# A decoder layer on eight cores: query, key, value, scores and energies in plain fp32 in place of three rounded passes, w_up loaded early, gate and up row-wise, and a new order of the work

## The chip, the cores and the metric

The kernel runs on the 8 cores of one Trainium2 chip, two cores to each of the four batch elements. No data passes between cores. The time is device microseconds (us) of the slowest core, as the median of several executions. The profile is one execution on the slowest core, here core 5.

Engines are named as the profile names them: PE is the matrix engine, PEld its weight loads, DVE the vector engine, ACT the scalar engine, POOL the general one, SP the engine that issues the DMAs.

## The reference

One decoder layer with normalization after each residual sum. Causal attention over 16 heads of 32 is followed by a mixing step, whose weights come from a softmax over the context, and by an FFN with ternary weights, activations rounded to 8 bits and a Walsh-Hadamard transform.

```python
# x: 4 x 512 x 512, ctx: 4 x 512 x 256, all fp32
def attn(x, w_qkv, w_o):                        # 16 heads, DH = 32
    q, k, v = split(x @ w_qkv)
    scores = where(causal, q @ k.T / sqrt(32), -inf)
    return (softmax(scores) @ v) @ w_o
def xattn(x, ctx, Wq, bq, Wk, bk):              # energies are 512 x 512
    query, key = ctx @ Wq.T + bq, ctx @ Wk.T + bk
    return x @ softmax(query @ key.T).T
def bitlinear(x, w):                            # round to 8 bits, weights to -1, 0, 1
    return act_quant(x) @ weight_quant(w).T     # weight scale: mean |w|
def ffn(x, w_gate, w_up, w_down):               # 512 -> 2048 -> 512
    inner = silu(bitlinear(x, w_gate)) * bitlinear(x, w_up)
    return bitlinear(fwht(inner), w_down)
x = layernorm(x + attn(x))
x = layernorm(x + xattn(x, ctx))
x = layernorm(x + ffn(x))
```

## The kernel before

**Tiles.** Each core owns two of the four 128-row tiles of its batch element, called slots s = 0 and s = 1. It computes keys and values for all 512 rows, and queries and everything later for its own 256. Heads come in four groups g of four; D = 512 is four chunks c of 128.

**The order.** `layer_steps()` returns one list of named steps, each with a PSUM bank out of eight (W0, W1, M0, M1, S0, S1, O0, O1). Every engine walks that list and issues, in order, the instructions that a step means for it. `full[bank]` counts what PE has finished in a bank, `emptied[bank]` what has been read out. Nothing is scheduled at run time: an engine that waits holds up all that stands behind it in its own list.

**The stages.**
- `x_split`, `wv_split`, `w_split` (a chunk each), `wx_split`, `ctx_split`: ACT rounds loaded data to a high part (`xT_hi`, `wqkv_hi`), DVE or POOL subtracts it from the data for a low part (L586, L440). `k`, `q`, `v`, `xproj` and `energy` are then three matmuls each, through `three_terms` (L797 to L799). `k_out` and `q_out` split their results again, on ACT and DVE, for the scores.
- `ms` (g, s): scores of four heads at once, each head on its own 32 rows of the array and in its own bank (L863, three passes), then the mask added by a bf16 matmul (L866). DVE takes the maxima of two heads per instruction (L645); ACT takes the exponentials (L509) and sums them on the way (`accum_out`).
- `pt`: PE transposes the exponentials (L876), DVE or ACT copies them out (`probsT`), by the table `DVE_TURNS`. `od`: the product with v, each head on 32 columns of the array (L886), then the inverse of the sums spread over the head's rows by four more matmuls (L890). ACT copies that to `o_inv`, DVE multiplies (`o`, L668).
- `wo`, `add`, `aT`, `x1T`, `xm`, `xadd`, `x_quant`: output projection, the mixing step and the rounding of the FFN's input. `abs`, `total`, `scale`, `tern`: mean of |w|, all `abs` on ACT, all rounding on DVE.
- FFN per slot and 512 columns n: `gate` and `up` (L931) have the weights stationary and come out transposed; `scaled` (DVE, L741) multiplies by the row's factor, which lies along the free dimension there and is spread by a matmul (`factor`, L923); `silu` on ACT, `inner` on DVE; `h1` (L938), `t2` (L943), `h2` (L948) are the transform; `y_max`, `y_scale`, `y_round`, `y_cast` round its result; `yT` and `down` (L962), `out` and `out_norm` end the slot.

**Loads.** SP issues all of them, in one queue: x, w_v and w_qk by chunk, the constants and the context, the four quarters of w_gate. It then waits for all splits to end before three quarters of w_up (the raw weights lie in the same memory, `FFN_B`), and for `xproj` before the fourth. w_o follows the last `k`, `q` and `v`; x_own and the Hadamard matrices stand behind it; w_down follows the ternary gate and up weights.

```python
def three_terms(out, lhs, rhs, start=True, stop=True):
    pe.matmul(out, lhs[0], rhs[1], start=start, stop=False)
    pe.matmul(out, lhs[1], rhs[0], start=False, stop=False)
    return pe.matmul(out, lhs[0], rhs[0], start=False, stop=stop)
```

## Time and profile before

| | |
|---|---|
| time, median of 3 runs | 149.03 us (148.2 to 149.2) |
| the profiled execution | 148.18 us; span of its slowest core 146.4 us |
| spans of the 8 cores | 144.9 to 146.4 us |
| granted PE clock, 8 cores | 0.987 to 0.996 of 2.4 GHz |
| busy in the span: PE, DVE, ACT, POOL | 130.4, 112.8, 97.4, 7.5 us |

The span runs from the first to the last instruction on a core; 1.8 us of the profiled execution lie outside it. Busy PE time holds the end of each matmul's pipeline too, so it overstates the work a little. An fp32 matmul stands in the trace as two records, an fp32r, a bf16 one or a transpose as one.

### The profile page before, as it was taken

What the parts mean: (1) busy time and instruction counts of PE and PEld (TensorE: products, weight loads), DVE (VectorE), ACT (ScalarE), POOL (GpSimd) and SP (SyncE); (2) the same over time, 40 slices, a digit from 0 to 9 for tenths busy, and PEclk for the clock granted to TensorE, in tenths of its full rate; (3) what the DMA queues carried; (4) which work ended last, traced back from release to release, by engine and by line L of the source; (5) the groups of instructions that cost most, each with busy time, mean ns of one, the idle gap of its engine ahead of it and who ended that gap; (6) DMA issues with size and microseconds to landing.
All of it is one profiled execution on the core that took longest, in us unless ns stands there. A gap on an engine that the chain in (4) does not pass through costs nothing.

```text
span 146.4 us, 3328 instructions; the slowest of 8 cores (144.9 to 146.4 us)
## 1 busy us (share of the span) xinstructions
PE 130.4 (89%) x1254; PEld 106.0 (72%) x1254; DVE 112.8 (77%) x217; ACT 97.4 (67%) x194; POOL 7.5 (5%) x17
## 2 busy tenths in 40 slices
PE   7898299999979899999899969889999999989940
PEld 7766188788757788777357743359999999979930
DVE  0345386466889888998999999899979989986761
ACT  3365547467997978999989471699264735398800
POOL 0023130000000000000000000202000000000021
PEclk9999999999999999999999999999999999999995
DMA  3999989999995000780000992960000000000011
GB/s 124 226 288 328 335 277 360 320 320 358 336 349 206 0 7 0 222 238 11 0 4 9 291 269 67 284 235 4 0 4 0 0 4 0 0 0 4 0 72 72
DMA packets 5054, 20.58 MB, mean 141 GB/s; under 512 B 816, under 2 KB 1072, under 8 KB 3376
## 3 DMA queue, kind: packets, MB, share of 16 engines
q1 hardware_dynamic: 5040, 20.38, 44.1%
q8 instruction: 10, 0.16, 0.4%
q14 instruction: 4, 0.03, 0.1%
HBM read 19.86 MB, written 0.52 MB: 139 GB/s over the span
## 4 chain that ended last, share of the span: by engine, by line
PE 52%; DVE 23%; DMA 8%; issue 6%; ACT 5%; SPq 2%; POOL 1%; POOLq 0%; DVEq 0%; ACTq 0%
PE banks L931 10%; DMA w_raw<-w_qk 8%; PE banks L797 5%; PE banks L798 5%; PE banks L799 5%; DVE rounded L685 5%; PE banks L938 5%; PE banks L948 5%; PE banks L863 3%; PE banks L876 3%; DVE neg_max L645 3%; ACT y_steps L566 2%; PE banks L912 2%; PE banks L866 2%; PE banks L943 2%
## 5 line engine op out<-in xcount | busy, mean ns | idle before, releaser
L509 ACT ACTIVATE exps<-banks,neg_max 128x512 f32<-128x512 f32 (+1 forms) x32 | 18.4, 585 | 4.9 <-DVE neg_max L645 4.9
L645 DVE TENSOR_REDUCE neg_max<-banks 128x2 f32<-128x1024 f32 (+1 forms) x16 | 14.7, 951 | 3.9 <-PE banks L866 3.9
L876 PE MATMUL banks<-ident,exps 128*128 128x128 f32 x96 | 13.5, 277 | 1.0 <-DVE probsT L658 0.4
L797 PE MATMUL banks<-xT_lo,wqkv_hi 128*128 128x512 f32 (+1 forms) x32 | 11.2, 350 | 3.1 <-DVE wqkv_lo L586 3.1
L876 PEld LDWEIGHTS banks<-ident,exps 128*128 128x128 f32 x96 | 10.8, 141 | 3.4 <-ACT exps L509 0.9
L586 DVE TENSOR_TENSOR wqkv_lo<-w_raw,wqkv_hi 128x1024 fp32r<-128x1024 f32 (+1 forms) x5 | 5.6, 1116 | 7.4 <-ACT wqkv_hi L469 7.3
L799 PE MATMUL banks<-xT_hi,wqkv_hi 128*128 128x512 f32 (+1 forms) x32 | 10.8, 337 | 0.0
L798 PE MATMUL banks<-xT_hi,wqkv_lo 128*128 128x512 f32 (+1 forms) x32 | 10.8, 336 | 0.0
L658 DVE COPY probsT<-banks 128x512 f32<-128x512 f32 x15 | 9.6, 680 | 0.4 <-PE banks L876 0.4
L797 PEld LDWEIGHTS banks<-xT_lo,wqkv_hi 128*128 128x128 f32 x32 | 6.0, 189 | 4.5 <-DVE wqkv_lo L586 3.7
L948 PE MATMUL banks<-hadamards,y1T 128*128 128x128 f32 x64 | 8.7, 278 | 0.5 <-ACT y_steps L566 0.5
L902 PE MATMUL banks<-wo_raw,oT 128*128 128x512 f32 x16 | 8.4, 616 | 0.1
L948 PEld LDWEIGHTS banks<-hadamards,y1T 128*128 128x128 f32 x64 | 7.8, 192 | 0.8 <-ACT y_steps L566 0.8
L560 ACT COPY y1T<-banks 128x512 f32<-128x512 f32 x8 | 4.6, 593 | 5.4 <-PE banks L943 5.4
L931 PE MATMUL banks<-x2qT,gate_t 128*128 128x128 bf16 x128 | 8.1, 219 | 0.0
L938 PE MATMUL banks<-hadamards,inner 128*128 128x128 f32 x64 | 8.0, 278 | 0.0
L912 PE MATMUL banks<-aT,x1T 128*128 128x512 f32 x16 | 7.3, 601 | 0.7 <-issue 0.7
L469 ACT CAST wqkv_hi<-w_raw 128x1024 fp32r<-128x1024 f32 x4 | 4.2, 1050 | 5.7 <-DMA w_raw<-w_qk 5.7
L931 PE MATMUL banks<-x2qT,up_t 128*128 128x128 bf16 x128 | 7.8, 219 | 0.0
L485 ACT ACTIVATE absolute<-up_raw 128x2048 bf16<-128x2048 f32 x4 | 7.7, 1933 | 0.0
L485 ACT ACTIVATE absolute<-down_raw 128x2048 bf16<-128x2048 f32 x4 | 7.7, 1914 | 0.1
L485 ACT ACTIVATE absolute<-gate_raw 128x2048 bf16<-128x2048 f32 x4 | 7.7, 1928 | 0.0
(151 smaller groups left out, 324.5 us busy)
## 6 DMA issues: line engine op xcount, KB each, us to landing
gate_raw<-gate SPq DMA_DIRECT2D x4, 1024.0 KB, 18.1
up_raw<-up SPq DMA_DIRECT2D x4, 1024.0 KB, 18.4
down_raw<-down SPq DMA_DIRECT2D x4, 1024.0 KB, 8.3
w_raw<-w_qk SPq DMA_DIRECT2D x4, 512.0 KB, 9.4
x_raw<-x_T SPq DMA_DIRECT2D x4, 256.0 KB, 7.4
w_raw<-w_v SPq DMA_DIRECT2D x4, 256.0 KB, 7.9
wo_raw<-w_o SPq DMA_DIRECT2D x1, 1024.0 KB, 7.3
ctx_raw<-ctx_T SPq DMA_DIRECT2D x1, 512.0 KB, 11.0
```

Of the source, the lines that this page charges most:

```text
L485: act.activation(absolute[min(k, 1)][:], raw[k][q], ACT.Abs, accum_out=abs_sum[:, k, q:q + 1]).then_inc(summed, 1)
L509: act.activation(exps[s][:, j, :], src[:, 0:Q if s == 0 else T], ACT.Exp, bias=neg_max[:, g, s, j:j + 1], accum_out=sums_of[:, g, s, j:j + ...
L645: dve.tensor_reduce(neg_max[:, g, s, j - 1:j + 1], every_bank[:, QUAD[j - 1]:QUAD[j] + 1, 0:Q if s == 0 else T], AX_X, ALU.max, negate=Tru ...
L658: dve.tensor_copy(probs_columns(s, n), src[:, :]).then_inc(emptied[bank], 1)
L797: pe.matmul(out, lhs[0], rhs[1], start=start, stop=False)
L798: pe.matmul(out, lhs[1], rhs[0], start=False, stop=False)
L799: return pe.matmul(out, lhs[0], rhs[0], start=False, stop=stop)
L876: ins = pe.transpose(out[:, at:at + P], exps[s][:, j, pos * P:(pos + 1) * P], ident[:])
L912: ins = pe.matmul(out[:, :], x1T[:, c, s * P:(s + 1) * P], aT[:, c, :], start=c == 0, stop=c == TT - 1)
L931: ins = pe.matmul(out[:, j * P:(j + 1) * P], weight[:, c, (4 * n + j) * P:(4 * n + j + 1) * P], x2qT[:, s, c * P:(c + 1) * P], start=c == ...
L938: ins = pe.matmul(out[:, j * P:(j + 1) * P], inner[:, n, j * P:(j + 1) * P], h128, start=True, stop=True)
L948: ins = pe.matmul(out[:, j * P:(j + 1) * P], y1T[:, n % 2, j * P:(j + 1) * P], h16, start=True, stop=True)
```

## The change

Eight things change at once:
1. The rounded halves go. `k`, `q`, `v`, `xproj`, `energy` and `ms` are one fp32 matmul each, on the loaded data. All split steps go, on ACT, DVE and POOL; `k_out`, `q_out` and `xproj` are one copy each.
2. w_qkv and x then lie elsewhere, so w_up is loaded directly behind w_gate, and x_own and the Hadamard matrices behind it.
3. The sums of the exponentials come from PE: in `od` every product with v is followed by the same product with ones. DVE takes the reciprocal of the 128x128 result (L650) and multiplies. The sums on ACT, `sums_inv` and the copy to `o_inv` go.
4. `gate` and `up` have the activations stationary and 512 weight columns moving. They come out by rows, so `silu` takes the row's factor as its scale; `scaled` and `factor` go. `inner` is transposed by a new step, `iT` (L901), copied to `innerT`, and then goes to `h1`.
5. `tern` is split in `t_round` (ACT or DVE) and `t_clip` (DVE), with two buffers.
6. `DVE_TURNS` now also shares out `abs`, `t_round`, `e_norm`, `v`, `h1`, `t2`, `yT`, `xproj`: of 24 `pt` copies DVE has 7 (15 before), of 12 `t_round` 7, of 12 `abs` 3.
7. The variance's small constant is added on DVE, not on POOL.
8. The order of all steps and their banks is new.

```diff
+CHOICE = ("abs", "t_round", "e_norm", "pt", "v", "aT", "x1T", "x2qT", "h1", "t2", "yT", "iT", "k_out", "q_out", "xproj")
...
-        do(("x_split", c), ("wv_split", c), ("w_split", c))
-        if c < KD // 2:
-            do(*[it[c:c + 1] for it in v + kq])
-        else:
-            do(*[it[c:c + 1] for it in kq])
-            if c == KD - 1:
...
-    do(("y_cast", 0, 3), ("y_max", 1, 3), ("y_scale", 1), at(S1, "down", 0, 0, parts=4)[0:2], ("y_round", 1, 0))
...
-    x_raw = mem.at("x_raw", mem.EXPS, [P, KD, T], F32)
-    w_raw = mem.at("w_raw", mem.FFN_B, [P, KD, 3 * D], F32)
...
-    wqkv = [mem.at(f"wqkv_{h}", mem.W_QKV + 24 * i, [P, KD, 3 * D], F32R) for i, h in enumerate(("hi", "lo"))]
-    xT = [mem.at(f"xT_{h}", mem.X_T + 8 * i, [P, KD, T], F32R) for i, h in enumerate(("hi", "lo"))]
+    x_raw = mem.at("x_raw", mem.X_T, [P, KD, T], F32)
+    w_raw = mem.at("w_raw", mem.W_QKV, [P, KD, 3 * D], F32)
...
@@ -400,16 +387,9 @@
...
-
-            sp.wait_ge(v_first_ready, 1)
-            sp.wait_ge(v_split_ready, KD - 1)
-            sp.wait_ge(split_ready, 2 * KD)
-            load_weights(1, 0, 1, 2)
-
-            sp.wait_ge(consts_ready, N_CONSTS)
-            wait_full(sp, ("xproj", 0))
-            wait_full(sp, ("xproj", 1))
-            load_weights(1, 3)
+            load_weights(1, 0, 1, 2, 3)
+            sp.dma_start(x_own[:], io["x_own"]).then_inc(own_loaded, 16)
+            sp.dma_start(hadamards[:], io["hadamards"]).then_inc(hadamards_loaded, 16)
 
...
-                if kind == "x_split":
-                    c = name[1]
-                    act.wait_ge(x_loaded[c], 16)
-                    act.copy(xT[0][:, c, :], x_raw[:, c, :]).then_inc(hi_ready, 1)
...
+                if kind == "silu":
...
+                    act.wait_ge(factor_ready, s + 1)
...
+                    at = bank_of[("gate", s, n)]
+                    act.activation(gated[:, n % 2, :], ps[at][:, :], ACT.Silu, scale=row[:, s, 3:4]).then_inc(emptied[at], 1)
+                if kind == "iT" and name not in DVE_TURNS:
...
-                    act.copy(factor[:, name[1], :], src[:, 0:P]).then_inc(emptied[bank], 1)
...
-                    wait_emptied(act, ("gate", s, n))
-                    act.activation(gated[:, n % 2, :], scaled[:, n % 2, :], ACT.Silu).then_inc(gated_ready, 1)
...
-                    dve.reciprocal(sums_inv[:, g, s, :], sums_of[:, g, s, :]).then_inc(inverted, 1)
...
+                    wait_full(dve, ("od", g, s))
...
+                    link(dve.reciprocal(o_inv[:, cols], ps[at][:, P:2 * P]))
                     dve.tensor_tensor(oT[:, g, cols], ps[at][:, 0:P], o_inv[:, cols], ALU.mult).then_inc(emptied[at], 1)
...
-                    link(dve.tensor_scalar(steps_of[:], raw[k][q], w_scale[:, k:k + 1], 1.0, ALU.mult, ALU.min))
-                    dve.tensor_scalar(ternary[k][q], steps_of[:], -1.0, None, ALU.max).then_inc(ternary_ready, 1)
...
+                    link(dve.tensor_scalar(rounded[buffer_of[k, q]][:], raw[k][q], w_scale[:, k:k + 1], None, ALU.mult))
...
+                    dve.tensor_scalar(ternary[k][q], rounded[buffer_of[k, q]][:], 1.0, -1.0, ALU.min, ALU.max).then_inc(ternary_ready, 1)
...
-                    dve.tensor_tensor(scaled[:, n % 2, :].rearrange("p (j r) -> p j r", j=4),
-                                      ps[at][:, :].rearrange("p (j r) -> p j r", j=4),
-                                      factor[:, s, :].rearrange("p (o r) -> p o r", o=1).to_broadcast([P, 4, P]),
-                                      ALU.mult).then_inc(emptied[at], 1)
...
+                    dve.tensor_tensor(inner[:, n % 2, :], ps[at][:, :], gated[:, n % 2, :], ALU.mult).then_inc(emptied[at], 1)
...
-            def three_terms(out, lhs, rhs, start=True, stop=True):
-
-                pe.matmul(out, lhs[0], rhs[1], start=start, stop=False)
-                pe.matmul(out, lhs[1], rhs[0], start=False, stop=False)
-                return pe.matmul(out, lhs[0], rhs[0], start=False, stop=stop)
...
-                        pe.wait_ge(split_ready, 2 * c + (1 if kind == "v" else 2))
-                        if kind == "v":
-                            if c == 0:
-                                pe.wait_ge(v_first_ready, 1)
-                            else:
-                                pe.wait_ge(v_split_ready, c)
+                        pe.wait_ge(x_loaded[c], 16)
+                        pe.wait_ge((wv_loaded if kind == "v" else w_loaded)[c], 16)
                         ends = {"start": c == 0, "stop": c == KD - 1}
                         if kind == "k":
                             cols = slice(D + name[1] * P, D + (name[1] + 1) * P)
-                            ins = three_terms(out[:, :], [h[:, c, cols] for h in wqkv], [h[:, c, :] for h in xT], **ends)
+                            ins = pe.matmul(out[:, :], w_raw[:, c, cols], x_raw[:, c, :], **ends)
...
-                        ins = three_terms(out[:, :], [h[:, cols] for h in wx], [h[:, c, :] for h in ctxT],
-                                          start=c == 0, stop=c == KC - 1)
+                        ins = pe.matmul(out[:, :], wx_raw[:, cols], ctx_raw[:, c, :], start=c == 0, stop=c == KC - 1)
...
-                    ins = three_terms(out[:, :], [h[:, t * P:(t + 1) * P] for h in xqk[0]], [h[:] for h in xqk[1]])
+                    ins = pe.matmul(out[:, :], xqk[0][:, t * P:(t + 1) * P], xqk[1][:], start=True, stop=True)
...
-                    for left, right in ((0, 1), (1, 0), (0, 0)):
-                        for j in range(HG):
-                            rows = slice(DH * j, DH * (j + 1))
-                            pe.matmul(ps[QUAD[j]][:, 0:n], qk[left][rows, g, s * P:(s + 1) * P], qk[right][rows, g, Q:Q + n],
-                                      start=(left, right) == (0, 1), stop=False)
+                    for j in range(HG):
+                        rows = slice(DH * j, DH * (j + 1))
+                        pe.matmul(ps[QUAD[j]][:, 0:n], qk[rows, g, s * P:(s + 1) * P], qk[rows, g, Q:Q + n],
+                                  start=True, stop=False)
...
-                    pe.wait_ge(inverted, inverses.after((g, s)))
-                    for j in range(HG):
-                        ins = pe.matmul(out[DH * j:DH * (j + 1), P:2 * P], sums_inv[:, g, s, j:j + 1].to_broadcast([P, DH]),
-                                        ident[:], start=False, stop=True)
+                        for j in range(HG):
+                            ins = pe.matmul(out[DH * j:DH * (j + 1), P:2 * P], ones[:, 0:DH],
+                                            probsT[s][:, j, pos * P:(pos + 1) * P], start=False, stop=pos == 2 * s + 1)
...
-                    for j in range(4):
-                        for c in range(KD):
-                            ins = pe.matmul(out[:, j * P:(j + 1) * P], weight[:, c, (4 * n + j) * P:(4 * n + j + 1) * P],
-                                            x2qT[:, s, c * P:(c + 1) * P], start=c == 0, stop=c == KD - 1)
...
+                    for c in range(KD):
+                        ins = pe.matmul(out[:, :], x2qT[:, s, c * P:(c + 1) * P], weight[:, c, n * 512:(n + 1) * 512],
+                                        start=c == 0, stop=c == KD - 1)
+                if kind == "iT":
+                    s, n = name[1:]
                     wait_emptied(pe, ("up", s, n))
                     for j in range(4):
-                        ins = pe.matmul(out[:, j * P:(j + 1) * P], inner[:, n, j * P:(j + 1) * P], h128, start=True, stop=True)
+                        ins = pe.transpose(out[:, j * P:(j + 1) * P], inner[:, n % 2, j * P:(j + 1) * P], ident[:])```

What moves is seen best in the order itself. PE after its ten warming matmuls, at the first load of x and w_qkv (the end of `v` 3, then `k` 0 and `q` 0, chunk 0), before:

```order
L797 MATMUL banks<-wqkv_lo,xT_hi 128x512
L798 MATMUL banks<-wqkv_hi,xT_lo 128x512
L799 MATMUL banks<-wqkv_hi,xT_hi 128x512
L797 MATMUL banks<-xT_lo,wqkv_hi 128x512
L798 MATMUL banks<-xT_hi,wqkv_lo 128x512
L799 MATMUL banks<-xT_hi,wqkv_hi 128x512
L797 MATMUL banks<-xT_lo,wqkv_hi 128x256
L798 MATMUL banks<-xT_hi,wqkv_lo 128x256
L799 MATMUL banks<-xT_hi,wqkv_hi 128x256
```

The same place now (L803 is `v`, L796 `k`, L800 `q`):

```order
L788 MATMUL banks<-ones 128x128 x10
L803 MATMUL banks<-w_raw,x_raw 128x512 x3
L796 MATMUL banks<-x_raw,w_raw 128x512
L803 MATMUL banks<-w_raw,x_raw 128x512
L800 MATMUL banks<-x_raw,w_raw 128x256
L803 MATMUL banks<-w_raw,x_raw 128x512 x2
```

Three matmuls on split data have become one on loaded data, and `v` of the next chunk comes forward.

PE at an `od` of each slot in the middle of attention, before (`probsT_78` is slot 0, `probsT_79` slot 1):

```order
L876 MATMUL banks<-ident,exps_77 128x128 x4
L886 MATMUL banks<-probsT_78,v_sb 32x128 x8
L890 MATMUL banks<-ident,sums_inv 32x128 x4
L876 MATMUL banks<-ident,exps_76 128x128 x4
L886 MATMUL banks<-probsT_79,v_sb 32x128 x16
```

The first half of an `od` of slot 1 now, behind a `pt`:

```order
L845 MATMUL banks<-ident,exps_66 128x128 x4
L855 MATMUL banks<-probsT_68,v_sb 32x128 x4
L858 MATMUL banks<-probsT_68,ones 32x128 x4
L855 MATMUL banks<-probsT_68,v_sb 32x128 x4
L858 MATMUL banks<-probsT_68,ones 32x128 x4
```

The four matmuls that spread the inverse sums have become as many products with ones as there are with v.

DVE at an `o` in the middle of attention, before:

```order
L651 RECIPROCAL sums_inv<-sums_of 128x4
L668 TENSOR_TENSOR oT<-banks,o_inv 128x128
L628 SCALAR_TENSOR_TENSOR qk_lo<-banks,qk_hi 128x256
L645 TENSOR_REDUCE neg_max<-banks 128x2
L668 TENSOR_TENSOR oT<-banks,o_inv 128x128
```

DVE there now:

```order
L632 TENSOR_REDUCE neg_max<-banks 128x2 x2
L640 COPY probsT_67<-banks 128x512
L670 TENSOR_SCALAR rounded_74<-gate_raw,w_scale 128x2048
L676 TENSOR_SCALAR gate_t<-rounded_74 128x2048
L650 RECIPROCAL o_inv<-banks 128x128
L651 TENSOR_TENSOR oT<-banks,o_inv 128x128
```

The reciprocal of 128x4 before `od` has become one of 128x128 behind it, in the way of the product.

PE in slot 0 of the FFN, before:

```order
L931 MATMUL banks<-x2qT,up_t 128x128 x32
L931 MATMUL banks<-x2qT,gate_t 128x128 x32
L931 MATMUL banks<-x2qT,up_t 128x128 x32
L897 MATMUL banks<-abs_sum,ones 128x4
L931 MATMUL banks<-x2qT,gate_t 128x128 x16
L918 MATMUL banks<-ident_b,x2q 128x128 x4
L938 MATMUL banks<-hadamards,inner 128x128 x8
```

And now:

```order
L895 MATMUL banks<-up_t,x2qT 128x512 x8
L895 MATMUL banks<-gate_t,x2qT 128x512 x4
L895 MATMUL banks<-up_t,x2qT 128x512 x4
L901 MATMUL banks<-ident,inner 128x128 x4
L895 MATMUL banks<-up_t,x2qT 128x512 x4
L901 MATMUL banks<-ident,inner 128x128 x8
L907 MATMUL banks<-hadamards,innerT 128x128 x4
```

Sixteen matmuls of 128 columns have become four of 512, and four transposes stand between `inner` and `h1`.

## Rows read from the trace of the kernel before

**Rows 1.** Windows: busy us (instructions) of each engine by stage, clock, DMA share.
```profile
5.70:18.40 12.70, 8.70 (x37) 6.68 (x37) 5.30 (x7) 6.59 (x9) 2.86 (x3) 1.00 1.02 311
18.40:98.10 79.70, 74.89 (x682) 54.15 (x683) 67.64 (x124) 61.61 (x136) 2.02 (x3) 1.00 0.59 190
98.10:132.40 34.30, 33.78 (x436) 33.48 (x434) 30.54 (x63) 21.27 (x37) 0.80 (x2) 1.00 0.01 2
132.40:146.40 14.00, 8.42 (x88) 7.36 (x85) 8.03 (x24) 5.44 (x10) 1.47 (x4) 0.89 0.10 39
```

**Rows 2.** Timeline of PE, first 20 us: start, duration, instruction, idle before.
```profile
1.05 4.64 PE L812 MATMUL banks<-ones 128*128 128x128 f32 x20 [1.05 <-DVE ones L592]
...
7.15 0.39 PE L797 MATMUL banks<-wqkv_lo,xT_hi 128*128 128x512 f32 x1
7.38 0.40 PE L798 MATMUL banks<-wqkv_hi,xT_lo 128*128 128x512 f32 x1
...
18.36 0.50 PE L797 MATMUL banks<-xT_lo,wqkv_hi 128*128 128x512 f32 x1 [2.77 <-DVE wqkv_lo L586]
```

**Rows 3.** Timeline of ACT, first 20 us: the last chunk of w_qk.
```profile
18.61 1.06 ACT L469 CAST wqkv_hi<-w_raw 128x1024 fp32r<-128x1024 f32 x1 [0.52 <-DMA w_raw<-w_qk]
```

**Rows 4.** Chain that ended last, in order of time: start, us, what, records.
```profile
50.28 0.87 PE banks L876 x8
...
88.55 3.55 PE banks L912 x8
...
105.64 1.84 PE banks L938 x16
...
113.17 0.89 PE banks L931 x16
...
131.45 0.96 PE banks L948 x8
...
132.43 0.70 DVE y_abs L757
```

**Rows 5.** Timeline of PE, 58 to 70 us.
```profile
59.68 1.08 PE L886 MATMUL banks<-probsT,v_sb 128*32 128x128 f32 x32
60.57 0.40 PE L890 MATMUL banks<-ident,sums_inv 128*32 128x128 f32 x8
60.91 0.66 PE L876 MATMUL banks<-ident,exps 128*128 128x128 f32 x4
61.59 0.39 PE L863 MATMUL banks<-qk_lo,qk_hi 32*128 32x256 f32 x4
...
62.15 0.61 PE L866 MATMUL banks<-masks,ident_b 128*128 128x256 bf16 x4
...
66.21 0.50 PE L863 MATMUL banks<-qk_lo,qk_hi 32*128 32x512 f32 x4
...
67.12 0.61 PE L866 MATMUL banks<-masks,ident_b 128*128 128x256 bf16 x4
```

**Rows 6.** Groups by line, shapes apart: count, busy us, mean ns, idle before.
```profile
L645 DVE TENSOR_REDUCE neg_max<-banks 128x2 f32<-128x1024 f32 x8 | 9.4, 1220 | 3.1 <-PE banks L866 3.1
...
L741 DVE TENSOR_TENSOR scaled<-banks,factor 128x512 f32<-128x512 f32 x8 | 5.5, 688 | 0.9 <-ACT factor L546 0.5 <-PE banks L931 0.3
...
L668 DVE TENSOR_TENSOR oT<-banks,o_inv 128x128 f32<-128x128 f32 x8 | 2.3, 286 | 0.2
...
L651 DVE RECIPROCAL sums_inv<-sums_of 128x4 f32<-128x4 f32 x8 | 1.4, 175 | 1.9 <-ACT exps L509 1.7
...
L638 DVE RECIPROCAL x_inv<-x_sum 128x1 f32<-128x1 f32 x4 | 0.6, 154 | 0.0
```

**Rows 7.** The tile up_raw: duration ns min/median/max, first and last start; landing times.
```profile
L400 SPq DMA_DIRECT2D up_raw<-up x4: 328/401/694, 21.2 to 31.9; - x4
L485 ACT ACTIVATE absolute<-up_raw x4: 1912/1931/1959, 61.2 to 73.2; 128x2048 bf16<-128x2048 f32 x4
...
DMA to landing us min/median/max: 15.1/18.4/22.4
```

## What the change should do, from the rows of before

> **What bounds the kernel now.** I read four views in this order. The windows come first: in the stretch from 18.4 to 98.1 us PE is busy for 74.9 of 79.7 us and DVE for 67.6, and from 98.1 to 132.4 us PE for 33.8 of 34.3 [rows 1]. The granted clock is 1.00 in both, which is the upper of its two levels, so nothing is to be had there. Second the timeline of PE: its ten warming matmuls end at 5.69 us, the three passes of a split product follow each other every 0.23 us (7.15 to 7.38), and the longest wait is the one of 2.77 us for the low half of w_qk, until 18.36 us [rows 2]. Third the chain that ended last, which gives a clean price per record: it runs through PE for most of the second half and leaves it only at 132.43 us, for the maximum of the last `h2` [rows 4]. Fourth the groups by line, for the vector engines. So PE is the bound: DVE is close to it before 98 us and slack behind it. The question is how many us of PE work the change adds before that last `h2`, and how many us of PE's waits it gives back.
>
> **PE's work, part by part.** A step of PE is what lies between two starts, not a record's duration.
>
> *Products from loaded data.* `k`, `v`, `xproj` and `energy` are 16 + 16 + 4 + 4 = 40 products of 512 columns. Each is three passes of 0.23 us now, 0.69 us [rows 2]. The form that takes their place, fp32 128x512 on 128 rows, stands in the trace as `xm`: 8 records, which are four products, in 3.55 us [rows 4]. That is 0.444 a record and 0.888 a product. So 40 x 0.198 = +7.9 us. The 16 products of `q` are half as wide: 0.444 for three times 0.115, +1.6 us. One plain fp32 product is dearer on PE than three rounded ones; what it saves is on the other engines.
>
> *Scores.* An `ms` of slot 1 takes 0.91 us for its three passes (66.21 to 67.12), one of slot 0 takes 0.56 us (61.59 to 62.15) [rows 5]; the masks do not change. The trace has no fp32 product on 32 rows. Its bounds: at the lower end four heads overlap as the rounded passes do, 0.888 + the 0.22 that the row has over 0.69, 1.11 us, and 0.66 us for slot 0; at the upper end they do not overlap at all, 4 x 0.888 = 3.55 and 1.78 us. I take the lower end, since `od` shows 16 fp32 products on 32 columns each in 0.89 us (59.68 to 60.57) [rows 5], a quarter of 16 x 0.222. So 4 x 0.20 + 4 x 0.10 = +1.2 us; the upper end is a rival below.
>
> *Sums by PE.* `od` of slot 1 gets 16 more such products, 0.89 us, and loses the four that spread the inverse, 0.34 us (60.57 to 60.91) [rows 5]; slot 0 gets 8, half of that. So 4 x 0.55 + 4 x 0.11 = +2.6 us.
>
> *FFN.* `gate` and `up` are 256 steps of 0.89 / 16 = 0.056 us now [rows 4] and 64 of four times the columns then: 14.3 us both ways, nothing. `iT` adds 32 transposes at 0.87 / 8 = 0.109 us [rows 4], +3.5 us, with no PE work gone for it but the two small `factor` matmuls, which I count as nothing. `h1`, `t2` and `h2` keep their 1.84 / 8 = 0.23 us a product and 0.109 a transpose.
>
> Together: 7.9 + 1.6 + 1.2 + 2.6 + 3.5 = **16.8 us more PE work** ahead of the last `h2`.
>
> **What PE gets back.** *At the start.* From 5.69 to 18.36 us PE runs 30 steps of 0.23 and 6 of 0.115 us, 7.6 us of work in 12.7: 5.1 us of waits, for halves that ACT and DVE make [rows 1, 2]. The new order has 18 products of 512 columns and two of 256 ahead of the first use of w_qk's last chunk, 16.9 us of work from 5.69 on, so PE comes to it at 22.6 us; that chunk lands at 18.6 [rows 3]. All of the 5.1 us come back. If the loads were later by more than 4 us, that cover would be gone and PE would wait for the difference.
>
> *Later.* Between 18.4 and 132.4 us PE is idle for 4.8 + 0.5 = 5.3 us [rows 1]. A record's busy time reaches 0.16 us past the next possible start (0.39 against 0.23) [rows 2], so some 15 to 20 short waits hide up to 3 us more: 5 to 8 us in all. How much returns depends on DVE and ACT. DVE loses the 21 subtractions, the eight `scaled` (5.5 us) [rows 6], five of twelve roundings and eight `pt` copies; it gets four `v` copies, three `abs` over 2048 columns (at twice the 1.22 us of 1024 [rows 6], 2.4 us each, 7.3 us) and eight reciprocals. ACT loses the roundings, the sums, the `o_inv` copies and three `abs`, and gets five roundings, eight `pt` and eight `iT` copies. Both end up well under PE. But every step now stands in one new order, and some waits are new: `t_round` on ACT waits for the scale and for a buffer, with copies for PE queued behind it, and `iT` puts one more read-out between `up` and `h1`. I take 3.5 us as returned, of 0 to 8.
>
> *The reciprocal.* One of 128x4 takes 175 ns and one of 128x1 takes 154, 7 ns for each further element [rows 6]; by that, 128x128 takes 0.15 + 127 x 0.007 = 1.04 us. The product of the same size takes 0.286 us [rows 6], which is the lower bound. I take 1.04, the row of the same operation: eight of them are 8.3 us in place of 1.4 (0.175 each) for `sums_inv`. DVE has room for it, but the last two `o` of slot 1 stand directly ahead of two parts of `wo`, which costs PE about 1 us there; it is inside the 3.5. The Trainium skill ("VectorE: DVE Perf Modes", "Walkthrough: the 8-slice pipeline in each mode") says that a reciprocal is a hardware divide with a repeat count of 8, against one pass for ordinary operations. That speaks against this part of the change, and the slope of 7 ns goes with it; with one pass per element the eight would be 2.3 us, and the forecast lower by 1 us at most.
>
> *At no price.* The early w_up: its last quarter is issued at 31.9 us and landed after 22.4 us at most, while the first `abs` of it starts at 61.2 us [rows 7]. PE and ACT never waited for it, so an earlier load gives nothing, and it queues behind x and w_qkv, so it takes nothing. SP is not held up by it either. The variance constant moves from POOL to DVE, a small instruction for a small one.
>
> **The sum.** The last `h2` ends at 132.4 + 16.8 - 5.1 - 3.5 = 140.6 us. From there to the end of the span it is 14.0 us now [rows 1, 4]: maximum, scale, four roundings, casts, transposes, two `down`, `out`, store. The steps and their sequence are the same after the change, with slot 0's `down` filling PE meanwhile, so 14.0 us again. That makes a span of 154.6 us, and with the 1.8 us outside it **156.4 us**, against 148.18 us of the profiled execution, which is 0.6% under the median of 149.03. With all 8 us returned it is 152, with none 160.
>
> **Rivals.**
>
> *Slower by more: the vector engines give out.* Mechanism: in attention DVE and ACT feed PE through `neg_max`, `exps` and `probsT` in the fixed order, and a long DVE item (a 2.4 us `abs`, a reciprocal) ahead of a maximum holds the quad of banks. For it: DVE is busy for 67.6 of 79.7 us there [rows 1]. Against it: DVE loses more than it gets. Price: waits grow by 0 to 7 us instead of shrinking, 160 to 167 us.
>
> *The scores do not overlap.* Upper end of above: 4 x 2.44 + 4 x 1.12 = 14.2 us more, 170 us. For it: the trace shows overlap by rows for rounded passes alone. Against: by columns it shows it for fp32.
>
> *Faster: the new products are cheaper than `xm`.* If a plain fp32 product ran at two records of 0.23 us, like the rounded passes that read the same four bytes, it would cost 0.46, and some 54 products' worth of columns (40, half of 16, and 6 for the scores) would save 0.43 each, 23 us: 133 us. It decides from the point where a product costs under 0.72 us, since 54 x 0.165 = 8.9 us bring the forecast under the present time by 1%. Against it: all records of `xm` show 0.444 [rows 4].
>
> *No change.* All waits are returned and the tail is a little over 1 us shorter: 150 us, at the edge of what a measurement of this kernel can tell, 1% either way. For it: an order without a gap is possible on paper. Against: each step back and forth between engines leaves short waits even in the present order.
>
> **Chances.** Forecast (151 to 160 us) 0.72, vector engines 0.13, no overlap 0.06, cheaper products 0.04, no change 0.05. Faster by over 1%: 0.04, within: 0.05, slower: 0.91. The range from 151 to 164 us takes in the forecast's bounds and the nearer half of the vector rival, and leaves out 0.2.
>
> **What would show it.** In the profile after: PE records of `k` and `v` at steps of 0.444 us, PE without a wait worth naming before 25 us; `ms` at 1.1 us; an `od` of slot 1 at about 1.8 us; the reciprocal near 1.04 us; `iT` at 0.44 us for four; the last `h2` near 141 us; PE busy for about 145 us. A granted clock under 0.98 or an idle PE of over 12 us between 25 and 140 us would make it wrong.

## The result and the profile after

The changed kernel takes **154.44 us** (median of four runs, 153.87 to 155.34) against 148.62 us for the kernel before (four runs on the same chip), a ratio of 1.038 with a 95% interval of 1.034 to 1.043: 5.8 us slower. The forecast of 156.4 us had the direction and 2.0 us too much. The profiled execution took 153.87 us; the span of its slowest core is 152.1 us, so 1.8 us lie outside, as before.

The same stages as in [rows 1], cut where the changed kernel's own stages end (us of the stretch, then busy us and instructions of PE, PEld, DVE, ACT and POOL, granted clock, DMA share, GB/s):

```profile
5.70:25.00 19.30, 18.70 (x44) 7.85 (x43) 1.77 (x4) 1.15 (x2) 0.00 (x0) 1.00 0.94 296
25.00:97.00 72.00, 71.77 (x699) 45.23 (x700) 54.19 (x91) 54.55 (x90) 0.65 (x1) 1.00 0.48 155
97.00:138.55 41.55, 40.54 (x285) 30.95 (x287) 33.45 (x67) 30.43 (x45) 0.72 (x1) 1.00 0.18 52
138.55:152.10 13.55, 8.38 (x84) 7.05 (x81) 8.65 (x27) 4.59 (x8) 1.10 (x2) 0.90 0.10 39
```

PE is now without work for 0.2 us in the 72 us of attention, where it was for 4.8 of 79.7 [rows 1], and DVE and ACT are both down to 54 us there. The kernel went from one that PE nearly bounds to one that PE bounds outright, and PE has more to do. PE's timeline shows the start and the price of a product (start, duration, instruction, idle before and its releaser; the records of one product follow each other as two):

```profile
5.48 3.05 PE L803 MATMUL banks<-w_raw,x_raw 128*128 128x512 f32 x6
8.51 1.09 PE L796 MATMUL banks<-x_raw,w_raw 128*128 128x512 f32 x2
...
13.51 2.74 PE L803 MATMUL banks<-w_raw,x_raw 128*128 128x512 f32 x6
16.08 0.59 PE L800 MATMUL banks<-x_raw,w_raw 128*128 128x256 f32 x2
...
19.95 4.45 PE L796 MATMUL banks<-x_raw,w_raw 128*128 128x512 f32 x10
25.14 1.13 PE L809 MATMUL banks<-ctx_raw,wx_raw 128*128 128x512 f32 x2 [0.73 <-DVE v_sb L581]
...
33.92 1.14 PE L832 MATMUL banks<-qk 32*128 32x512 f32 x8
34.99 0.61 PE L835 MATMUL banks<-masks,ident_b 128*128 128x256 bf16 x4
35.44 1.89 PE L800 MATMUL banks<-x_raw,w_raw 128*128 128x256 f32 x8
37.17 3.60 PE L796 MATMUL banks<-x_raw,w_raw 128*128 128x512 f32 x8
40.60 1.02 PE L803 MATMUL banks<-w_raw,x_raw 128*128 128x512 f32 x2
...
61.49 0.43 PE L855 MATMUL banks<-probsT,v_sb 128*32 128x128 f32 x8
...
63.38 1.09 PE L845 MATMUL banks<-ident,exps 128*128 128x128 f32 x8
...
106.36 0.60 PE L901 MATMUL banks<-ident,inner 128*128 128x128 f32 x4
106.80 1.03 PE L895 MATMUL banks<-up_t,x2qT 128*128 128x512 bf16 x4
```

From 37.17 to 40.60 us stand four products: 0.857 us each. The four score products of an `ms` of slot 1 take 1.07 us together (33.92 to 34.99), an `od` of slot 1 takes 1.89 (61.49 to 63.38), and the four transposes of an `iT` 0.44 (106.36 to 106.80). The long wait of [rows 2] for a low half is gone; in its place stands one of 0.73 us that was not there before, ahead of `xproj`. The chain that ended last says where it comes from (start, us, what):

```profile
11.14 12.29 DMA masks_raw<-masks
23.46 0.43 DVE masks L565
23.89 1.21 DVE v_sb L581 x2
25.14 3.70 PE banks L809 x8
...
83.13 3.44 PE banks L882 x8
...
138.55 0.70 DVE y_abs L738
140.16 2.43 ACT y_steps L533 x4
```

DVE converts the masks ahead of the copies of v in its order, and the masks land 12.3 us after their issue, behind x, w_v, w_qk and what `xproj` reads in SP's queue, and ahead of w_gate and w_up. On the eight cores of this execution that wait is 0 (three cores) to 1.13 us, 0.4 us on the mean. The last `h2` ends at 138.55 us, against 132.43 in [rows 4], and the tail behind it is 13.55 us. Of DVE's groups, those that answer to [rows 6]:

```profile
L632 DVE TENSOR_REDUCE neg_max<-banks 128x2 f32<-128x1024 f32 x8 | 9.4, 1219 | 2.1 <-PE banks L835 2.1
L650 DVE RECIPROCAL o_inv<-banks 128x128 f32<-128x128 f32 x8 | 7.6, 954 | 1.4 <-PE banks L858 1.2 <-DVE oT L651 0.2
L616 DVE TENSOR_REDUCE abs_sum<-up_raw 128x1 f32<-128x2048 f32 x1 | 2.3, 2280 | 0.0
```

On the chip of the first eight experiments most cores that ran the changed kernel or a variant close to it were granted a clock of about 0.82 from some 10 us on, which makes 175 to 202 us of their times, so those kernels are compared by the **mean span of the cores with a granted clock of 0.98 or more**, beside the changed kernel itself (c0_changed).

### The profile page after: what moved, and what is told of

It reads as the page before. It is cut to its first block, busy times and chain, and to the rows that moved or that the text cites. A ratio compares the mean times of both kernels' runs of the same rounds, so it can differ in the third digit from the quotient of the medians.

```text
span 152.1 us, 3014 instructions; the slowest of 8 cores (149.5 to 152.1 us)
## 1 busy us (share of the span) xinstructions
PE 144.0 (95%) x1127; PEld 95.7 (63%) x1130; DVE 98.2 (65%) x188; ACT 92.0 (60%) x145; POOL 2.8 (2%) x10
## 4 chain that ended last, share of the span: by engine, by line
PE 61%; DMA 16%; DVE 7%; SPq 7%; issue 5%; ACT 3%; POOLq 0%; POOL 0%; ACTq 0%
DMA masks_raw<-masks 8%; DMA down_raw<-down 7%; PE banks L845 7%; PE banks L917 5%; PE banks L872 5%; PE banks L796 5%; PE banks L832 5%; PE banks L855 4%; PE banks L800 4%; PE banks L858 3%; PE banks L907 3%; PE banks L835 3%; PE banks L809 2%; PE banks L912 2%; PE banks L895 2%
## 5 line engine op out<-in xcount | busy, mean ns | idle before, releaser
L632 DVE TENSOR_REDUCE neg_max<-banks 128x2 f32<-128x1024 f32 (+1 forms) x16 | 14.6, 953 | 8.0 <-PE banks L835 8.0
L457 ACT COPY qk<-banks 128x512 f32<-128x512 f32 x4 | 2.4, 594 | 22.4 <-PE banks L796 22.4
L803 PE MATMUL banks<-w_raw,x_raw 128*128 128x512 f32 x32 | 15.8, 607 | 0.0
L796 PE MATMUL banks<-x_raw,w_raw 128*128 128x512 f32 x32 | 14.9, 597 | 0.0
L845 PE MATMUL banks<-ident,exps 128*128 128x128 f32 x96 | 13.3, 275 | 0.0
L845 PEld LDWEIGHTS banks<-ident,exps 128*128 128x128 f32 x96 | 11.0, 141 | 3.6 <-issue 3.0
L484 ACT COPY probsT<-banks 128x512 f32<-128x512 f32 x17 | 9.2, 594 | 2.2 <-PE banks L858 1.4
L796 PEld LDWEIGHTS banks<-x_raw,w_raw 128*128 128x128 f32 x32 | 5.8, 190 | 7.3 <-issue 7.2
L855 PE MATMUL banks<-probsT,v_sb 128*32 128x128 f32 x192 | 9.9, 276 | 0.0
L858 PE MATMUL banks<-probsT,ones 128*32 128x128 f32 x192 | 9.8, 273 | 0.0
L803 PEld LDWEIGHTS banks<-w_raw,x_raw 128*128 128x128 f32 x32 | 6.0, 199 | 5.3 <-issue 5.2
L650 DVE RECIPROCAL o_inv<-banks 128x128 f32<-128x128 f32 x8 | 7.6, 954 | 1.4 <-PE banks L858 1.2
L895 PE MATMUL banks<-up_t,x2qT 128*128 128x512 bf16 x31 | 7.8, 379 | 0.2 <-ACT gated L510 0.2
L800 PE MATMUL banks<-x_raw,w_raw 128*128 128x256 f32 x32 | 8.0, 382 | 0.0
L907 PE MATMUL banks<-hadamards,innerT 128*128 128x128 f32 x64 | 7.9, 276 | 0.0
L895 PE MATMUL banks<-gate_t,x2qT 128*128 128x512 bf16 x30 | 7.6, 379 | 0.1
```

What stands on the lines that cost most here:

```text
L632: dve.tensor_reduce(neg_max[:, g, s, j - 1:j + 1], every_bank[:, QUAD[j - 1]:QUAD[j] + 1, 0:Q if s == 0 else T], AX_X, ALU.max, negate=Tru ...
L796: ins = pe.matmul(out[:, :], w_raw[:, c, cols], x_raw[:, c, :], **ends)
L800: ins = pe.matmul(out[:, 0:Q].rearrange("p (s t) -> p s t", s=SLOTS), w_raw[:, c, cols], own, **ends)
L803: ins = pe.matmul(out[:, :], x_raw[:, c, t], w_raw[:, c, 2 * D:], **ends)
L845: ins = pe.transpose(out[:, at:at + P], exps[s][:, j, pos * P:(pos + 1) * P], ident[:])
L855: pe.matmul(out[DH * j:DH * (j + 1), 0:P], v_sb[:, pos, head * DH:(head + 1) * DH], probsT[s][:, j, pos * P:(pos + 1) * P], start=pos == 0 ...
```

## The experiments

**c0_changed.** No edit. 

> The changed kernel itself, as the measure for the others on one chip: 154.4 us, spans of undisturbed cores of 150 to 152 us.

Measured: eight cores with a span of 149.6 to 151.0 us, mean 150.4. The kernel before has 145.6 us there over 92 cores (0.96 or more), so the change costs 4.8 us on a mean core.

**e5_before_one_fp32: the fp32 products alone, in the kernel before.**

```diff
-                pe.matmul(out, lhs[0], rhs[1], start=start, stop=False)
-                pe.matmul(out, lhs[1], rhs[0], start=False, stop=False)
-                return pe.matmul(out, lhs[0], rhs[0], start=False, stop=stop)
+                return pe.matmul(out, lhs[0].bitcast(F32), rhs[0].bitcast(F32), start=start, stop=stop)
```

> One part of the change alone: the kernel before, in which each product of q, k, v, xproj and energy is one plain fp32 product of the upper halves in place of three passes (the two passes with lower halves are left out; the halves are still made, and the order stays). Up to 18.4 us PE waits for halves anyway and the dearer products fill its waits. Behind that stand 22 products of k and v and 8 of xproj and energy, each 0.86 - 0.69 = 0.17 us dearer, and 14 of q at 0.085: 5.1 + 1.2 = 6.3 us. If PE sets the end there, 148.6 + 6.3 = 155 us, a ratio of 1.042. If the waits behind 18.4 us (5.3 us that can be seen) take them up, 150 to 152 us. If products are no dearer than three passes, 148.6 us.

Measured: 153.51 us against 148.11, a ratio of 1.034 (1.027 to 1.041); the mean span over all cores is 150.5 us, 5.0 over before. This one part costs as much as the whole change. That is 1.3 us under the 6.3 of pure work. Behind 18.4 us PE is busy for 76.3 of 79.7 us, where it was for 74.9 [rows 1], so 1.4 us of its waits are gone there, which would account for it.

```profile
18.40:98.10 79.70, 76.32 (x620) 46.81 (x620) 63.39 (x109) 56.73 (x130) 1.27 (x1) 1.00 0.54 172
```

**e1_one_strip: four score products on the same rows of the array.**

```diff
-                        rows = slice(DH * j, DH * (j + 1))
+                        rows = slice(0, DH)
```

> The changed kernel, but in `ms` all four heads read the 32 rows of the first head of q and k, so that the four score products stand on the same rows of the array (the scores of three heads of each four are therefore those of the first). If PE's work sets the end and four products on four different groups of rows run side by side (1.07 us for four of 512 columns in the changed kernel's trace), they now follow each other at the price of a full product, 4 x 0.86 = 3.44 us for slot 1 and 1.72 for slot 0: 4 x 2.37 + 4 x 1.08 = 13.8 us more, 168 us. If the vector engines set the pace of attention instead, part of it is hidden, 158 to 164 us. If a product on 32 rows is simply cheaper, whichever rows, 154.4 us as the changed kernel.

Measured: 167.1 us (five cores), 16.7 more than c0. On core 0, at a mean clock of 0.98:

```profile
48.84 3.70 PE L832 MATMUL banks<-qk 32*128 32x512 f32 x8
52.47 0.61 PE L835 MATMUL banks<-masks,ident_b 128*128 128x256 bf16 x4
...
57.76 1.99 PE L832 MATMUL banks<-qk 32*128 32x256 f32 x8
59.68 0.50 PE L835 MATMUL banks<-masks,ident_b 128*128 128x256 bf16 x3
```

Slot 1 takes 3.63 us in place of 1.07 and slot 0 takes 1.92 in place of 0.64: by these rows 4 x 2.56 + 4 x 1.28 = 15.4 us more PE work. The span of core 0 holds some 1.8 us that are not work: its granted clock is 0.91 in the 20 us from 85 to 105. What is left, 14.9 us, is the work almost in full. On the same rows a product on 32 rows costs a full one (3.63 / 4 = 0.91 us), so the four overlap where they stand on different rows. PE's added work in attention comes out nearly one for one.

**e9_turned_twice: more PE work in the FFN.**

```diff
-                    for j in range(4):
+                    for j in (0, 1, 2, 3, 0, 1, 2, 3):
                         ins = pe.transpose(out[:, j * P:(j + 1) * P], inner[:, n % 2, j * P:(j + 1) * P], ident[:])
```

> The changed kernel with the four transposes of each `iT` issued twice: 32 more transposes at 0.109 us, 3.5 us. If PE sets the pace in the FFN too, 3.5 us on the mean span of undisturbed cores (150.4 us for the changed kernel on the chip of the other runs), so 153.9 us; if the FFN has waits that take it up, 151 to 152.5 us.

Measured, on another chip, all cores at 0.99 or more: 156.62 us, mean span 154.1. The changed kernel was not run there; its mean span was 150.4 us on the chip above and 151.0 in its own four runs, so 3.1 to 3.7 us more for 3.5 us of work. PE sets the pace in the FFN too.

**e7_fewer_sums: less PE work in attention.**

```diff
-                        for j in range(HG):
-                            ins = pe.matmul(out[DH * j:DH * (j + 1), P:2 * P], ones[:, 0:DH],
...
+                        for j in range(HG if pos == 2 * s else 0):
+                            pe.matmul(out[DH * j:DH * (j + 1), P:2 * P], ones[:, 0:DH],
```

> The changed kernel in which the sums by PE in `od` take the diagonal block of keys alone: in slot 1 12 of 16 sum products are left out, in slot 0 4 of 8 (so the inverse is that of a part of the sum). By the steps of 0.055 us that is 4 x 0.66 + 4 x 0.22 = 3.5 us less PE work in attention. If PE alone sets the pace there, 150.9 us. If DVE and ACT are right behind it, part of it turns into new waits: 152 to 154 us.

Measured: 148.0 us (eight cores), 2.4 less than c0. More PE work costs in full, less of it gives back two thirds. That DVE and ACT, close behind, take the rest is argued here; the trace of the next run shows such waits.

**e2_two_passes: products at half the price.** All products of q, k, v, xproj and energy go through `product`:

```diff
+            def product(out, lhs, rhs, start=True, stop=True):
+                pe.matmul(out, lhs, rhs, start=start, stop=False)
+                return pe.matmul(out, lhs, rhs, start=False, stop=stop)
...
-                            ins = pe.matmul(out[:, :], x_raw[:, c, t], w_raw[:, c, 2 * D:], **ends)
+                            ins = product(out[:, :], top(x_raw[:, c, t]), top(w_raw[:, c, 2 * D:]), **ends)
```

> The changed kernel, but each product of k, q, v, xproj and energy is two bf16 passes over the upper halves of the same loaded numbers (the lower halves are left out, and the sum is doubled). Two passes should take 0.46 us in place of 0.86, and 0.23 in place of 0.43 for q: 40 x 0.40 + 16 x 0.20 = 19.2 us less PE work. The rival that counts PE work alone says 154.4 - 19.2 = 135 us. My theory says that the part of it before 25 us buys nothing, since the loads (w_qk's last chunk at 18 to 19 us, the masks at 23.5 us) then end last there, and that only the 25 products' worth behind it count, 25 x 0.40 = 10 us, of which vector engines take back 0 to 4: 144 to 149 us. If vector engines bind already, over 151 us.

Measured: 148.70 us, mean span 145.7 (all 32 cores, 0.96 or more), 4.7 less than c0 for 19.2 us less PE work; the rival that counts PE alone falls. The 20 products of 512 columns and two of 256 that stand ahead of `xproj` hold 8.4 us of the 19.2. The start shows what is late next:

```profile
8.68 0.39 PE L781 MATMUL banks<-x_raw,w_raw 128*128 128x512 bf16 x1 [2.17 <-DMA w_raw<-w_qk]
...
20.79 0.39 PE L782 MATMUL banks<-x_raw,w_raw 128*128 128x512 bf16 x1
25.30 0.61 PE L781 MATMUL banks<-ctx_raw,wx_raw 128*128 128x512 bf16 x1 [4.13 <-DVE v_sb L581]
25.71 0.63 PE L782 MATMUL banks<-ctx_raw,wx_raw 128*128 128x512 bf16 x1
```

PE waits for loads, then 4.13 us for the copies of v behind the masks, and starts `xproj` no earlier than the changed kernel does (25.30 against 25.14 us, the slowest core of each). Behind it PE waits another 2.3 us for `exps` and 1.2 us for `e_sb`, which the changed kernel's does not. So the prediction's third rival, cheaper products at 133 us, would not have come to that figure either: the plain products of the changed kernel fill a start that the loads set anyway.

**e3_inverse_twice: more work for DVE.**

```diff
                     link(dve.reciprocal(o_inv[:, cols], ps[at][:, P:2 * P]))
+                    link(dve.reciprocal(o_inv[:, cols], ps[at][:, P:2 * P]))
```

> The changed kernel with each of the eight 128x128 reciprocals done twice: 8 x 0.95 = 7.6 us more for DVE between 40 and 95 us, none for PE. PE sets the end: 154.4 to 156 us, the 1 us or so from the two `o` of slot 1 that stand right ahead of parts of `wo`. If the vector engines set the pace (the first rival of the prediction), 158 to 162 us.

Measured: 153.5 us (14 cores), 3.1 more than c0 for 7.6 us: over my 0 to 1.6, under the rival's 3.6 to 7.6. On core 5, at full clock, PE waits for `oT` at a part of `wo` of slot 0 and at one of slot 1; at the second the prediction had put the price of the inverse:

```profile
66.73 1.12 PE L873 MATMUL banks<-wo_raw,oT 128*128 128x512 f32 x2 [0.76 <-DVE oT L652]
...
97.78 1.10 PE L873 MATMUL banks<-wo_raw,oT 128*128 128x512 f32 x2 [1.11 <-DVE oT L652]
```

**e4_late_w_up: the early load undone.**

```diff
-            load_weights(1, 0, 1, 2, 3)
+            wait_full(sp, ("k", 0))
+            load_weights(1, 0, 1, 2)
+            wait_full(sp, ("xproj", 0))
+            wait_full(sp, ("xproj", 1))
+            load_weights(1, 3)
```

> The changed kernel with SyncE's waits ahead of w_up put back: three quarters after `k` of group 0, the last after both `xproj`. If the early load is worth nothing, 154.4 us within 0.8. If it is what let `abs` of w_up and the steps behind it run without waits, 156 us or more. If w_up's traffic holds up the masks, which land at 23.4 us and make `xproj` wait 0.73 us, 153.5 us.

Measured: 150.7 us (eight cores), 0.3 more than c0. Loading w_up without waiting is worth nothing that can be told.

**e10_masks_later: the new wait taken away.**

```diff
-    do(..., at(O1, "q", 0, parts=4)[1:2], ("masks",))
+    do(..., at(O1, "q", 0, parts=4)[1:2])
...
-    do(..., ("q_out", 0), ("abs", 0, 0))
+    do(..., ("q_out", 0), ("masks",), ("abs", 0, 0))
```

> The changed kernel with VectorE's `masks` step behind the copies of v and the read-out of `xproj` instead of ahead of them. The trace of the changed kernel shows `xproj` waiting 0.73 us for v_sb, whose copies stand behind the conversion of the masks, which land at 23.4 us. If that is the cause, 0.7 us less on the mean span of undisturbed cores, 149.7 us; if the loads of `xproj` itself (or its bias) come no earlier, no change.

Measured, on the chip of e9: 153.24 us, mean span 150.4. The wait is gone (`xproj` follows `k` without idle time):

```profile
20.37 4.46 PE L796 MATMUL banks<-x_raw,w_raw 128*128 128x512 f32 x10
24.66 3.60 PE L809 MATMUL banks<-ctx_raw,wx_raw 128*128 128x512 f32 x8
```

It is gone on all eight cores. Whether its price came through cannot be told, since on the mean of the changed kernel's eight cores it was 0.4 us and not the 0.7 of one: the kernel before is 0.4 us longer on this chip than on c0's (mean spans 146.0 and 145.6), which would make it 0.4 us less than the changed kernel; against that kernel's own runs (151.0) it is 0.6 us less.

**e6_before_third_plain and e8_before_v_plain: the early start without the other prices.** Both are the kernel before with plain fp32 from the loaded data for part of the first products; e6 for the third chunk of v, k and q of group 0, e8 for all chunks of them, and without v's halves. In both the work on the third chunk moves forward, and SP's load of w_up waits for those products too, as it goes to the memory that they read. The condition of e8 (in e6 it is the third chunk):

```diff
+                        plain = kind == "v" or name[1] == 0
+                        if plain:
+                            pe.wait_ge(x_loaded[c], 16)
+                            pe.wait_ge((wv_loaded if kind == "v" else w_loaded)[c], 16)
...
+                        x_at, w_at = ([x_raw], [w_raw]) if plain else (xT, wqkv)
```

> The kernel before, in which the third of the four chunks of v and of k and q of group 0 is multiplied in plain fp32 from the loaded numbers, v's four products ahead of k's and q's; all else in three passes as before. The change's gain at the start without its price: 4.5 products at 0.17 = 0.8 us more work on PE, and the wait of 2.77 us for the low half of that chunk gone. If PE sets the end, 2.0 us less, 146.6 us, a ratio of 0.987. If DVE, which still makes every low half, is late next, 148 to 149 us.

> The kernel before with v and k and q of group 0 in plain fp32 from the loaded numbers in all four chunks, v's halves no longer made at all (GpSimd's three subtractions, ScalarE's four copies and one subtraction of VectorE go); the other groups of k and q, xproj, energy and scores stay in three passes. 16 + 4 products cost 0.17 us more each and 4 of q 0.085, 3.7 us; PE no longer waits for halves before the first other q. PE would end that q at 5.5 + 20 x 0.857 + 4 x 0.43 + 4 x 0.345 + about 0.7 of waits for loads = 26.4 us or earlier, against 26.2 to 27.5 us on two cores of the kernel before. If the slowest core is the one whose halves come late, 1 us less than before, a ratio of 0.993; if the vector engines set the pace behind it, 1.000.

Measured: e6 148.99 us against 148.11, a ratio of 1.004 (0.999 to 1.008): no gain. On its slowest core the wait for the third chunk is gone, but the second chunk's halves are late, and PE comes back at half the clock (last section):

```profile
12.94 0.64 PE L797 MATMUL banks<-wqkv_lo,xT_hi 128*128 128x512 f32 x1 [1.78 <-POOL wqkv_lo L438]
13.38 0.63 PE L798 MATMUL banks<-wqkv_hi,xT_lo 128*128 128x512 f32 x1
```

The 2.77 us of [rows 2] were those of one core; on four others of that execution of the kernel before the same wait is 0.8 to 1.0 us. What I meant to take away was on most cores smaller, or not there.

e8: 147.98 us against 148.95, a ratio of 0.996 (0.993 to 0.999), faster than both kernels by a little. PE waits for one load and for no half:

```profile
8.40 1.45 PE L792 MATMUL banks<-x_raw,w_raw 128*128 128x512 f32 x4
11.12 3.67 PE L792 MATMUL banks<-w_raw,x_raw 128*128 128x512 f32 x8 [1.26 <-DMA w_raw<-w_v]
```

In these runs plain fp32 paid only where it replaced a wait, and by 0.4%.

## Why the prediction was right, and where it missed

*PE is the bound, and the change adds to it.* Right. Added PE work shows in full or nearly (e1: 14.9 for 15.4 us; e9: 3.1 to 3.7 for 3.5). Taken away it gives less (e7: 2.4 of 3.5; e2: 4.7 of 19.2), which the prediction had not worked out.

*PE's work, 16.8 us.* Too much by 1.9: 14.9 us. The mechanism stands, the price of a product was mis-sized: 0.857 us and not 0.888. I had divided a chain item of 3.55 us [rows 4] by its eight records; it runs to the end of the last record, while steps from start to start (37.17 to 40.60 us) are what counts, as the prediction's own rule said. The kernel before had such a step in `wo`, two products in 1.72 us:

```profile
74.29 1.88 PE L902 MATMUL banks<-wo_raw,oT 128*128 128x512 f32 x4
76.01 0.60 PE L876 MATMUL banks<-ident,exps 128*128 128x128 f32 x4
```

That is 40 x 0.031 = 1.2 us, for q 16 x (0.444 - 0.432) = 0.2, for `ms` (1.07 and 0.64 us measured) 0.2. Three more terms nearly cancel. Each of the eight `od` takes 0.1 us more than forecast (1.89 for 1.78 in slot 1, 1.01 for some 0.9 in slot 0), 0.8 us in all. `gate` and `up`, put at nothing, take 1.72 us for two of them together where they took 1.78, 8 x 0.06 = 0.5 less, and the two `factor` steps that went were 0.29 us each, 0.6. The Trainium skill ("FP8 and Floating Point Precision", "TensorE Precision Notes") has true fp32 as four passes through the array. The trace nearly agrees: a product is 0.857 / 0.228 = 3.8 of the rounded passes (0.228 us each, twelve of them from 19.51 to 22.25 us in the kernel before). By these rows alone, one plain product costs more than three passes.

*Scores overlap.* Right, and e1 shows why. *`iT`.* As predicted: 0.44 us for four transposes.

*The start.* All waits for halves came back, and the products fill the time till w_qk's last chunk is there. But all of the 5.1 us did not come back, since new waits stand in their place. From 5.48 to 25.14 us PE has 20 products and two halves of one, 20 x 0.857 + 2 x 0.432 = 18.0 us of work in 19.7; so 5.1 + 0.2 (the earlier start) - 1.7 = 3.6 us came back. Of the 1.7, 0.9 are lost ahead of `xproj`, 0.73 of them seen as idle time: I let SP's order pass without asking who waits for the masks, and DVE converts them ahead of the copies of v. Some 0.5 are lost ahead of the first `k`, where three products take 3.03 us in place of 2.57 (5.48 to 8.51). The overlap of records hides that on this core; on three others the trace shows PE waiting there, for 0.3 to 0.6 us, for the first chunk of w_qk. I had asked only when its last chunk lands.

*Later waits, 3.5 us of 0 to 8.* The sum of the measured terms leaves 132.4 + 14.9 - 3.6 - 138.55 = 5.2 us for it; that is a remainder, not a measurement. The idle time that can be seen behind the start fell from 5.3 us to 0.2 + 1.0 us, 4.1 of them. That the rest are waits hidden by the overlap of records is not shown. In all 8.8 us came back for a forecast of 8.6: that this sum came out so near is luck, since it was 1.5 us too high at the start and 1.7 too low later.

*The reciprocal at 1.04 us.* 954 ns measured; with 156 ns for 128x1 in the same trace that is 6.3 ns for each further element, near the 7 of the row. The Trainium skill ("VectorE: DVE Perf Modes", "Walkthrough: the 8-slice pipeline in each mode") has a reciprocal as a hardware divide with a repeat count of 8. The trace agrees that it takes longer than an ordinary operation: 954 ns against 292 for the product of the same size, 3.3 times. In attention PE hardly waits for it (0.2 us idle in 72), but e3 shows that there was room for one, not for two: PE then waits 0.76 + 1.11 us for `oT`, and 3.1 us show in the span.

*The early w_up at nothing.* Right (e4: 0.3 us).

*The tail, 14.0 us.* 13.55 us. Altogether 132.4 + 14.9 - 3.6 - 5.2 = 138.5, + 13.55 + 1.8 = 153.9 us, the profiled execution, by way of the remainder above. Against the 156.4 us forecast for it, PE's work makes 1.9 us of the 2.5 that were too much, and the tail 0.45. One core of each kernel stands for eight here (before core 5, after core 6); the cores of the changed kernel's profiled execution differ by 2.6 us.

*Rivals.* Vector engines giving out: not in the changed kernel, though e3, e7 and e2 place them close behind PE. Scores without overlap: would have cost 15.4 us by e1's rows, 1.2 more than priced. Cheaper products: could not have given 133 us (e2: 148.7, with the scores still plain). No change: the parts other than the products come close to it. By e5 the products alone cost 5.0 us on a mean core and the whole change costs 4.8, so the sums, `iT` and the scores, some 7 us of PE work, would have been paid by the waits that went. That is a difference of two measurements, not a run of those parts alone, which was not made.

## What to carry to other kernels

Where the matrix engine is busy for over nine tenths of a stage, price a change by what it adds there, in steps from start to start, and expect added work in full and removed work in part. A plain fp32 product is dearer than three rounded passes; here it paid only where the engine would otherwise wait for the halves, as at the start. Read a wait that a change is to remove on several cores before it is put in the sum.

## What the runs showed that I had not expected

An engine that waits can come back at half the clock. In e2, behind the 4.13 us wait, bf16 passes of 512 columns step by 0.43 us in place of 0.23, at a granted clock of 0.51 (the lower of the two levels, 1.2 GHz, for nearly all of the stretch):

```profile
21.00:25.30 4.30, 0.17 (x1) 0.00 (x1) 1.62 (x3) 0.83 (x2) 0.00 (x0) 0.96 0.99 348
25.30:28.40 3.10, 3.10 (x8) 1.13 (x9) 0.75 (x1) 0.00 (x0) 0.00 (x0) 0.51 0.99 351
```

Seven of the eight cores of that execution fall so; core 6 does not, at 1.00 from 25 to 30 us behind a wait of 3.29 us, and its span is 143.5 us against 145.1 to 147.0. So e2's gain of 4.7 us holds the price of the fall. In e6, behind waits of 0.75 and 1.78 us, eight passes step by 0.43 us too. In the kernel before, behind the 2.77 us of [rows 2], none does on core 5; but on cores 1 and 4 of the same execution, behind waits of 1.55 and 2.56 us, some seven do. Core 4:

```profile
11.31 0.50 PE L797 MATMUL banks<-xT_lo,wqkv_hi 128*128 128x512 f32 x1 [2.56 <-DVE wqkv_lo L586]
...
13.15 0.77 PE L797 MATMUL banks<-wqkv_lo,xT_hi 128*128 128x512 f32 x1 [0.52 <-POOL wqkv_lo L440]
13.71 0.63 PE L798 MATMUL banks<-wqkv_hi,xT_lo 128*128 128x512 f32 x1
```

What decides between them is left open. Each such fall costs some 8 x 0.2 = 1.6 us. On none of the changed kernel's eight cores is there one at the start: with waits of 1.13 us at most, the granted clock is 1.00 on all of them from 5.7 to 25 us. The waits that the plain products replace had this price too, on some cores.
